# Gated delta rule on one core: state increments and inverse corners as 128-row products, and the work between the recurrence's steps cut into 34 smaller units

**Profiler page.** The page is one execution under the profiler, slowest core; times in us unless marked ns, Lnnn a source line. Parts: engine busy times, 40 slices in busy tenths (PEclk is TensorE's granted clock), DMA queues, the critical chain, the costliest instruction groups (busy, mean ns, idle before and its releaser), DMA issues. The chain is left out here.

```text
span 4510.6 us, 78839 instructions
## 1 busy us (share of the span) xinstructions
PE 4071.9 (90%) x27906; PEld 2727.9 (60%) x27906; DVE 2672.1 (59%) x7005; ACT 2269.5 (50%) x6185; POOL 658.7 (15%) x570
## 2 busy tenths in 40 slices
...
DMA packets 402210, 318.95 MB, mean 71 GB/s; under 512 B 289248, under 2 KB 339104, under 8 KB 399776
## 3 DMA queue, kind: packets, MB, share of 16 engines
...
...
## 5 line engine op out<-in xcount | busy, mean ns | idle before, releaser
L2338 ACT ACTIVATE d_heads_VP<-d_heads_chain,d_GALL 128x128 f32<-128x128 f32 x512 | 187.6, 366 | 666.4 <-PE d_heads_chain L2240 664.8
L2474 DVE SCALAR_TENSOR_TENSOR d_heads_S<-d_heads_S,d_GALL,d_heads_chain 128x128 f32<-128x128 f32 x768 | 232.5, 344 | 436.2 <-PE d_heads_chain L2245 436.2
L598 ACT ACTIVATE b_heads_PR<-b_heads_sc,b_heads_NM 128x384 f32<-128x384 f32 (+3 forms) x512 | 272.5, 534 | 200.3 <-DVE b_heads_NM L666 200.3
L2415 POOL TENSOR_TENSOR d_heads_RM<-d_heads_MS,d_heads_mhalf 128x4 f32<-128x4 f32 x128 | 130.3, 1018 | 1204.3 <-DVE d_heads_MS L2487 1204.3
L1956 DVE SCALAR_TENSOR_TENSOR d_front_CY<-d_front_proj,d_CW,d_front_CY 128x511 f32<-128x511 f32 (+2 forms) x384 | 271.9, 745 | 46.3 <-ACT d_front_CY L1867 41.7
L2452 DVE SCALAR_TENSOR_TENSOR d_heads_CY<-d_heads_value,d_CW,d_heads_CY 128x511 f32<-128x511 f32 (+2 forms) x384 | 284.7, 742 | 22.3 <-ACT d_heads_CY L2298 20.4
L2154 PE MATMUL d_heads_value<-all_XT,d_heads_WVZ 128*128 128x512 f32 x512 | 271.2, 613 | 17.3 <-POOL d_heads_UBD L2396 17.3
L2272 PE MATMUL d_heads_projected<-d_heads_WO,d_heads_OT 128*128 128x256 f32 x1024 | 276.5, 394 | 0.7 <-ACT d_heads_OT L2357 0.7
L2466 DVE SCALAR_TENSOR_TENSOR d_heads_UU<-d_heads_chain,d_GALL,d_heads_VB 128x128 f32<-128x128 f32 x448 | 156.6, 350 | 193.5 <-PE d_heads_chain L2227 193.5
L2175 PE MATMUL d_heads_value<-d_heads_WVZ,all_XT 128*128 128x256 f32 x1024 | 269.9, 386 | 0.6 <-DVE d_heads_CY L2452 0.6
L2245 PE MATMUL d_heads_chain<-d_heads_VP,d_heads_KD 64*128 64x128 f32 x1792 | 220.4, 323 | 54.0 <-ACT d_heads_VP L2338 54.0
...
## 6 DMA issues: line engine op xcount, KB each, us to landing
...
d_heads_GE<-d_gerows SPq DMA_DIRECT2D x128, 256.0 KB, 5.4
...
d_heads_ITB<-d_it SPq DMA_DIRECT2D x128, 128.0 KB, 2.7
...
```

The lines of the kernel that those rows point to most:

```text
L598: nc.scalar.activation(PR[p % 3][j][:, 0:width(p)], SC[p % 2][j][:, 0:width(p)], ACT.Exp, bias=NM[:, u % 2, t, slot:slot + 1], scale=-1.0 ...
L2474: stt(S[:, h, :], S[:, h, :], gate(i, GEL0 + h, c), R[h][:, HD:2 * HD], ALU.mult, ALU.add).then_inc(su, 1)
```

**Starting point.**

- time, median of 3 runs: 4512.85 us (4510.68 to 4514.79)
- span of the profiled execution: 4510.6 us
- PE, DVE, ACT, POOL busy in it: 4071.9, 2672.1, 2269.5, 658.7 us
- the visits, from the first VP to the last: 2003.2 to 4010.8 us

**Computes.**

```python
attn = -(k_beta @ k.T * decay_mask)          # strictly lower, 64 x 64
attn = inverse_by_rows(attn) + eye           # (I - attn)^-1, a unit triangular inverse
value_corrected, k_cumdecay = attn @ v_beta, attn @ (k_beta * g_exp)
k_decay_all = exp(clip(g_last - g, -30, 30))
def chunk_step(state, c):                    # 8 steps, one after the other
    v_prime = v_c - kcd_c @ state
    out = (q_c @ state) * ge_c + intra @ v_prime
    new_state = state * gel_c + (k_c * kd_c).T @ v_prime
core = rmsnorm(core * silu(z)); out = core @ W_out
```

**Patch.** Eight things are changed, all but the first in `delta_heads`.

1. The decay of the keys is kept twice in `GALL` (`KDEC0`, `KDEC1`), each zero on the other head's 64 partitions; POOL clears the two in `delta_gates`.
2. The keys' transposes are copied by ACT four chunks at a time to a new tile `KR`, and POOL multiplies them by the two decays to `KD`, which is now 128 partitions by 8 chunks by 2 heads. Eight ACT instructions of a visit become two, and POOL gets four more.
3. The increments use all 128 rows of `KD` and `VP`, the other head's rows being zero.
4. The corners: `CT`, `ZS` and the new `UL` hold four 32 x 32 blocks on a diagonal, with zeros around. Sixteen 32 x 32 products per half become four products with 128 rows and columns, of 32 moving columns in the first stage and 64 in the second, all in one bank. POOL clears these tiles at the stage's start (10 memsets, 5 before).
5. The loads for them: 4 for TT, 4 for UL, 4 for CT in place of 2, 0 and 2, so 21 DMAs a visit on SP's queue in place of 13.
6. Value projections are cut into products of 256 columns. A unit is now one product of 256 columns, four transposes, or two corner products; 34 of them stand in the 24 slots, two in each slot with sub 1, one in each other, but for slot 23, which has three.
7. On PE the order in a slot is now recurrence, output, `back`, and the projection of the output last; most units have other slots.
8. ACT, DVE and POOL pieces follow: taps on DVE in slots 4 to 9 (were 2 to 7), `VB` in 22 and 23 (were 19 and 22), `SZ` in 14, 15, 20, 21 (were 8, 9, 15, 16), corner copies in 16 and 20 (were 14 and 17).

The diff, cut to its core:

```diff
+        KR = ring("KR", [P, 4, HD])
+        KD = ring("KD", [P, NCH, GROUPS, HD])
...
-        CT, TT = ring("CT", [P, NCH, HB]), ring("TT", [P, NCH, HB])
-        ZS = s.sb("ZS", [P, NCH, HB])
+        CT, TT = ring("CT", [P, NCH // 2, P]), ring("TT", [P, NCH // 2, HB])
+        UL = ring("UL", [P, NCH // 2, 2 * HB])
+        ZS = s.sb("ZS", [P, NCH // 2, P])
...
+        zeroed = (*ITB, *UBD, *CT, *UL, ZS)
...
+                for h, par, rows in corner:
+                    sp.dma_start(TT[i % 2][rows, :, :], half(tq_d[g], h, 0, par)).then_inc(ctl[i % 2], 16)
+                for h, par, rows in corner:
+                    sp.dma_start(UL[i % 2][rows, :, par * HB:(par + 1) * HB], half(uq_d[g], h, 1, par)).then_inc(ull[i % 2], 16)
...
+                def corner_left(half):
+                    if half == 0:
+                        pe.wait_ge(krs, 2 * i + 2)
+                        pe.wait_ge(ctl[i % 2], 128 * (i // 2 + 1))
+                    for m in range(2 * half, 2 * half + 2):
+                        mm = nc.tensor.matmul(BT[:, m * HB:(m + 1) * HB], CT[i % 2][:, m, :], TT[i % 2][:, m, :],
+                                              start=True, stop=True)
...
                 if sub == 2:
                     pe.wait_ge(vpc, NCH * i + c + 1)
+                    if c == 0:
+                        pe.wait_ge(kds, 4 * (i + 1))
                     if c < NCH - 1:
                         for h in range(GROUPS):
-                            mm = nc.tensor.matmul(R[h][:, HD:2 * HD], KD[i % 2][hrows(h), c, :], VP[c % 2][hrows(h), :],
+                            mm = nc.tensor.matmul(R[h][:, HD:2 * HD], KD[i % 2][:, c, h, :], VP[c % 2][:, :],
                                                   start=True, stop=True)
                         mm.then_inc(st, 1)
...
-                if n in (5, 6, 11, 12):
+                if n in (7, 10):
                     q = n // 10
                     act.wait_ge(ktr, 2 * i + q + 1)
-                    for c in range(4 * q + 2 * (n % 2 == q % 2), 4 * q + 2 * (n % 2 == q % 2) + 2):
-                        nc.scalar.activation(KD[i % 2][:, c, :], BT[:, (c % 4) * P:(c % 4 + 1) * P], ACT.Copy,
-                                             scale=gate(i, KDEC, c)).then_inc(kds, 1)
+                    if i > 0:
+                        act.wait_ge(kds, 4 * (i - 1) + 2 * q + 2)
+                    nc.scalar.copy(KR[q][:, :, :], BT[:, :].rearrange("p (c n) -> p c n", c=4)).then_inc(krs, 1)
...
+                if n in (8, 11):
+                    q = n // 11
+                    pool.wait_ge(krs, 2 * i + q + 1)
+                    for h in range(GROUPS):
+                        decay = GALL[:, i // BATCH, i % BATCH, KDEC0 + h, 4 * q:4 * q + 4].unsqueeze(2).broadcast_to([P, 4, HD])
+                        nc.gpsimd.tensor_tensor(KD[i % 2][:, 4 * q:4 * q + 4, h, :], KR[q][:, :, :], decay, ALU.mult
+                                                ).then_inc(kds, 1)
```

More of the change, by code:

```diff
@@ L1575, in delta_gates @@
         bank, rbank, ebank = s.ps("bank"), s.ps("rows_bank"), s.ps("rows_exp_bank")
-        ld, steps, acts, made, st, lld, gd, turned, rows, placed = (s.sem(n) for n in (
-            "loaded", "dve_step", "act_step", "summed", "stored", "last_loaded", "g", "turned", "rows", "placed"))
+        ld, steps, acts, made, st, lld, gd, turned, rows, placed, cleared = (s.sem(n) for n in (
+            "loaded", "dve_step", "act_step", "summed", "stored", "last_loaded", "g", "turned", "rows", "placed", "cleared"))
         blk = s.block()
@@ L2062, in delta_heads @@
         lower = lambda h: slice(h * CHUNK + HB, (h + 1) * CHUNK)
+        zeroed = (*ITB, *UBD, *CT, *UL, ZS)
+        FILLS = 1 + len(zeroed)
+        corner = [(h, par, slice((2 * h + par) * HB, (2 * h + par + 1) * HB)) for h in range(GROUPS) for par in range(2)]
         @blk.sync
@@ L2180, in back @@
-                if n in (12, 13):
-                    h = n - 12
-                    bank = (BT, BO)[h]
-                    if h == 0:
-                        pe.wait_ge(kds, 8 * i + 8)
-                        pe.wait_ge(ctl[i % 2], 64 * (i // 2 + 1))
-                    elif i >= 2:
-                        pe.wait_ge(added, 2 * (i - 1))
-                    for c in range(NCH):
-                        mm = nc.tensor.matmul(bank[lower(h), c * HB:(c + 1) * HB], CT[i % 2][upper(h), c, :],
-                                              TT[i % 2][upper(h), c, :], start=True, stop=True)
-                    mm.then_inc(zl, 1)
```

242 lines of the change are left out of this document (143 added, 99 removed).

**Effect.** New time over old: 0.9603, so faster.

The changed kernel takes 4340.07 us (median of 4 runs, 4332.75 to 4342.53), the kernel before 4513.82 (4 runs, 4510.68 to 4525.88). The ratio is 0.9603, 95% interval 0.9584 to 0.9621. The forecast was 4334 us, and the profiled execution's span, 4331.0, stands against 4331.6 in its sum.

The account below looks back on a forecast made before the run. PE's queue, fillers included, was taken to bound the chunk. Visits summed to 1827.5 against 2010.6 us, -183, plus 4 for the start: span 4331.6, forecast 4334 us. Range 4285 to 4432.

Parts of the forecast that it names:

- A chunk is 3.50 us: Inverse product to inverse product: PE's queue to the increments, then the path through S, 3.50 us against 4.01 before.
- sign of being wrong: S to filler no longer 1.23 us, UU waiting for DVE in b = 3, or PE waiting for DMA at its corner.
- The whole array costs no second product: Increments on 128 rows cost PE the same until the inner output starts; a chunk gains 0.2 us on PE.
- paid in full: Rival: the increments' second product costs 0.21 us in each of 448 chunks, 4429 us; chance 0.12.
- DVE in chunk 1, +0.3: In inversion visits S, a tap and an inversion step precede UU on DVE: 0.3 us lost in chunk 1.
- POOL's hold: In chunk 2 of inversion visits, DVE steps meeting POOL's products are held to their end, delaying UU: 0.6 us.
- The rival without a hold: DVE gets its steps in between POOL's products: 45 visits x 0.9 = 40 us less, 4293 us; chance 0.15.
- Chunk 6 and 7 of ACT: Corner copies make ACT's chunk 6 3.7 us, 0.1 lost; chunk 7, without increment or state product, takes 3.0.
- b = 2: In chunk 5 TO takes 1.93 us on ACT and makes VP 0.7 us late: a visit of 29.5 us.
- The rival in which the clock falls: DVE holds of 1 us in chunks 2 and 3 plus a lower clock costing 1 us, 45 visits: 4424; chance 0.18.
- Start, +4 us: Before the visits, five more clears and eight more loads lengthen PE's wait: 4 us, bounds 2 and 6.
- the rival of a dear product: POOL's product with the decay is slow like a power: at 3 us each, 4609 us; chance 0.04.

Follow-up runs that it names:

- Kernel 1: The changed kernel with only the increments undone, each head on its own 64 rows of KD and VP again: 4355.35 us.
- Kernel 7: The changed kernel with 32 x 32 corners, increments on 64 rows and keys decayed by eight ACT instructions, so new slots and small units alone: 4364.73 us.
- 10: The changed kernel with the last two SZ in slot 22, POOL's KD products in slots 16 and 17, and increments on 64 rows: 4305.1 us.
- kernel 5: The changed kernel with the last two SZ moved to slot 22 and POOL's KD products moved to slots 16 and 17: 4281.16 us.
- kernel 3: The changed kernel with decayed keys made by eight ACT instructions again, no products on POOL, and increments on 64 rows: 4338.43 us.
- Kernel 6: The changed kernel with each of POOL's four KD products done twice, first into a tile nobody reads: 4353.07 us.
- Kernel 4: The changed kernel with the last two SZ moved from slot 21 to slot 22 on ACT, behind VP of chunk 7: 4298.63 us.
- 2: The changed kernel with only the corners undone, 32 x 32 products with the loads and clears of before: 4352.55 us.
- 8: The changed kernel with 32 x 32 corners and the last two SZ moved to slot 22: 4344.12 us.

**Why the prediction was right, point by point.**

**A chunk is 3.50 us, PE's queue up to the increments and the path through S behind them: right.** Chunks 0 to 5 of a plain visit are 20.92 together (20.9 predicted), and with the wait for OT removed a plain visit is 27.44 (27.5 predicted). In chunks 1 to 6 of visit 35 the filler behind the state products starts 1.24 behind S, where the forecast took 1.23. Kernel 1 agrees: its PE has 0.16 more to do in a chunk, and chunks 1 to 3 grow by 0.07 only, so PE's queue alone isn't the bound. Kernel 7 shows that the deal of the work is most of the gain, 150.6 of 177.3 us, though not which part of the deal. UU in b = 3 waits for PE or follows a tap without delay (1.18 behind S), and between the first visit and the last PE waits for no load, so no sign of being wrong came about.

**The whole array costs no second product: right.** The rival "paid in full", 4429, falls with kernels 1 and 10, which lose by going back. The size was too high: I wrote 0.2 us a chunk on PE; PE has 0.16, and of the 1.1 us a visit that this makes 0.24 to 0.45 stay in the change and 0.08 to 0.46 in kernel 5.

**A corner unit is 0.43: right** within 0.04.

**DVE in chunk 1, +0.3: too high.** It is 0.05 (b = 0), 0.26 (b = 1) and 0.17 (b = 2).

**POOL's hold: right in its place and mechanism, mixed in size.** Chunks 1 and 2 together cost 1.2 us over a plain visit in the forecast; they cost 0.47 (b = 0), 1.15 (b = 1), 0.69 (b = 2). With the products elsewhere (kernel 5) chunk 2 is 3.58, 3.74 and 3.60, so the hold itself costs 0.32, 0.63 and 0.40, where 0.6 was taken. The held TMP takes 0.56 to 0.66, 1.03 and 0.66 (0.75 was expected). The rival without a hold, 4293, falls with the row of TMP (1.03 instead of 0.40) and with kernel 3. Kernel 6 adds that the hold lasts to the end of one product.

**Chunk 6 and 7 of ACT: the step that failed.** I wrote "chunk 7 has no increment or state product: ... = 3.0" and took its fillers as ready. I had counted ACT's chunk 6 only to VP, 3.7 and 0.1 lost. It is 3.69, so the count was right (chunk 6 loses 0.20 by it, where 0.1 was taken), but OT stands at the end of that row, and PE's second filler of chunk 7 reads it. That is 0.50 a visit, the largest error. Kernel 4 takes it away and gets 36.2 us, of which chunk 7 gives 0.46 and chunk 6 0.20 a visit in b = 3. The way to see it beforehand was in the views that I had: whoever follows ACT's row to VP has to follow it for each other product of the row too.

**b = 2: a size wrong.** I took 0.7 us as lost when VP is late behind TO. Chunk 5 is 0.54 longer than in b = 3, but chunks 6 and 7 are 0.36 and 0.19 shorter; nothing is lost over the three (10.63 against 10.64), since the wait for OT, which the other visits have, finds PE late already. In kernel 4, where that wait is gone, b = 2 loses 0.38 over the three (10.36 against 9.98). I had priced TO's lateness as if the visit had no other. PE's timeline there, in visit 34, and then the stretch about it:

```profile
3001.07 0.71 PE L2297 MATMUL d_heads_chain<-d_heads_VP,d_heads_KD 128*128 128x128 f32 x4 [0.18 <-ACT d_heads_VP L2396]
```

```profile
3000.00:3004.00 4.00, 3.82 (x32) 3.10 (x30) 1.19 (x4) 3.74 (x10) 0.00 (x0) 1.00 0.00 0
```

The clock stays at 1.00 (2.4 GHz), where it read 0.64 behind the 1.58 us wait. The rival in which the clock falls, 4424, doesn't come about: the waits of 0.63 us before the inverse product leave it at 1.00 too, as the stretch of 500 us shows.

**Start, +4 us: wrong in sign.** PE's wait for POOL's clears is 19.2 us where it was 17.3, as expected longer, but the first VP is 2.5 us earlier. Of these 2.5 us 1.0 lies in the stage ahead. From its last instruction to the first VP it is 28.9 us before and 27.4 in the change; it is 26.2 to 27.9 in the kernels with ten clears and 24.1 to 25.3 in the three with five (2, 7 and 8). So the clears and loads cost some 2.4 us, where I took 4, and something that I put at nothing took some 4 off: between the kernel before and kernel 7 the clears are the same, and the deal of the first visit's preparation isn't. That it is this deal isn't shown. From the last instruction of the visits' stage to the end nothing changed (487.5 against 487.4). PE's wait, with the other two rows that count here:

```profile
L2176 PE MATMUL d_heads_value<-all_XT,d_heads_WVZ 128*128 128x256 f32 x1024 | 293.2, 390 | 19.2 <-POOL d_heads_ZS L2454 19.2
L2321 PE MATMUL d_heads_projected<-d_heads_WO,d_heads_OT 128*128 128x256 f32 x1024 | 288.4, 394 | 19.7 <-ACT d_heads_OT L2415 19.5
L2475 POOL TENSOR_TENSOR d_heads_KD<-d_heads_KR,d_GALL 128x512 f32<-128x512 f32 x256 | 269.7, 1074 | 283.8 <-ACT d_heads_KR L2364 283.8
```

These rows, from the page's costliest groups, have the wait for OT too, 19.5 us in sum, and POOL's product at 1.07, at the lower bound of 1.06 to 1.27; the rival of a dear product needed 2.3.

**The sum.** By visits, measured less predicted: -0.13, +0.51, -0.70 and +0.60 for b = 0 to 3, 15 times, and 4 more plain ones at +0.60: 4.2 + 2.4 = +6.6 against a length that came out +6.3 (1830.3 + 3.5 = 1833.8 against 1827.5). The start gave -2.5 - 4 = -6.5. The forecast of 4334 hit for its main term, and its last 7 us by chance; within the visits too b = 2, priced too high, hides part of what the wait for OT cost in the others.

What stays open: what sets how long a step is held in b = 0, 1 and 2 with the same work on POOL. The trace shows that the loss in chunk 2 (0.42, 0.89, 0.52) follows the length of the held TMP, but no run moved step and product against each other by a few tenths alone. Open is also which part of kernel 7's deal brings what: the size of the units, PE's order or ACT's slots. And whether KD on ACT with the last SZ later would beat 4281 us wasn't tried.
